# Another order of the block products in a Strassen-Winograd transformer layer, with weight buffers by a table and 512-token chunks

### Which function is being tuned?

```python
x = x + 0.5 * ffn(layernorm(x), w12, b12, w3, b3)
x = x + attention(layernorm(x), Wq, Wk, Wv, Wo)
x = x + 0.5 * ffn(layernorm(x), w12, b12, w3, b3)
# x: [4, 2048, 4096]; ffn: silu(x @ w12a + b) * (x @ w12b + b) @ w3 + b3, hidden width 4096
# attention: for every token, its 32 query heads against its 8 key heads (each repeated 4 times)
```

### What does the change do?

The products of a step go 5, 7, 1, 6, 4 (before: 5, 1, 6, 4, 7; the last step 5, 1, 7, 4, 6; in both the first step has 1 ahead of 5). A table gives each weight load the buffer whose last reader comes first in program order. Activations lie in chunks of 512 tokens with the 8 sub-chunks one after the other (before: of 256, the two halves of 512 tokens apart), so that a residual block moves in one transfer of 2048-byte pieces (before: two transfers of 1024-byte pieces), a gate block in 1024-byte pieces (before 512), and the attention's output in 512-byte pieces (before 4096). The sums of results move to other products: C22 behind product 6, C21 behind product 4. The code also has paths under `again` (the sums of another projection with the same weights); no projection sets it. The core of the diff:

```diff
+def slots(projs):
+
+    last = {"c": 7, "d": 4, "a": 1, "s1": 6, "b": 2, "s": 3}
+    busy = [(-1, None, None)] * NRAW
+    for q, p in enumerate(projs):
+        for b, j in p.loads:
+            k = min(range(NRAW), key=lambda i: busy[i][0])
+            p.slot[(b, j)] = k
+            p.before[(b, j)] = busy[k][1:]
+            prev = busy[k]
+            n = 1 if prev[1] is None else prev[1].nth[prev[2]] + 1
+            p.nth[(b, j)] = n
+            busy[k] = (10000 * q + p.at[(last[b], j)].s, p, (b, j))
+    return [(b[1].nth[b[2]]) for b in busy]
...
-            order = (1, 5, 4, 6, 7) if j == 0 else ((5, 1, 7, 4, 6) if j == p.J - 1
-                                                   else (5, 1, 6, 4, 7))
+            if j == 0:
+                order = (1, 5, 7, 6, 4)
+            elif p.again:
+                order = (5, 1, 7, 6, 4)
+            else:
+                order = (5, 7, 1, 6, 4)
...
-            for b in (("a", "c", "d") if j == 0 else ("c", "d", "a")):
+            for b in (("a", third, "d") if j == 0 else (third, "d", "a") if not p.again
+                      else (third, "a", "d")):
                 p.loads.append((b, j))
...
-                names = [("U2", j), ("U4", j)]
-                if j == p.J - 1:
-                    names += [("U3", j), ("C22", j), ("C21", j)]
-            elif u.i == 7 and j != p.J - 1:
-                names = [("U3", j), ("C22", j), ("C21", j)]
+                names = [("U2", j), ("U4", j), ("U3", j), ("C22", j)]
+            elif u.i == 4:
+                names = [("C21", j)]
...
-            p.dxT2r, p.dxT4, p.dxT2, p.dxT3 = ndx + 7, ndx + 8, ndx + 12, ndx + 16
+            p.dxT2r, p.dxT3, p.dxT4, p.dxT2 = ndx + 7, ndx + 11, ndx + 12, ndx + 16
...
+            if i < 3:
+                return xs[k][:, 2048 * i:2048 * i + 2048].rearrange("p (c n) -> p c n", c=8)
+            kq, t = (i - 3) // 2, (i - 3) % 2
+            return xs[k][:, 6144 + 4096 * kq:10240 + 4096 * kq].rearrange(
+                "p (c t n) -> p c t n", c=8, t=2)[:, :, t]
...
             def raw_load(g, n):
                 p, (b, j) = loads[n]
-                m = n - NRAW
-                if m >= 0:
-                    q, (c, i) = loads[m]
+                q, before = p.before[(b, j)]
+                if q is not None:
+
+                    c, i = before
                     if c == "c":
                         g.wait_ge(mm, q.at[(7, i)].mm1)
+                    elif c == "s1":
+                        g.wait_ge(mm, q.at[(6, i)].mm1)
+                        g.wait_ge(dS, q.at[(7, i)].S)
                     elif c == "d":
                         g.wait_ge(mm, q.at[(4, i)].mm1)
                     elif c == "a":
                         g.wait_ge(mm, q.at[(1, i)].mm1)
                         g.wait_ge(dS, q.at[(7, i)].S)
-                        g.wait_ge(dS, q.at[(6, i)].S)
+                        if not q.again:
+                            g.wait_ge(dS, q.at[(6, i)].S)
                     elif c == "b":
...
-                                for e in range(2):
-                                    sy.dma_start(
-                                        out=rbuf(b.r)[:, 512 * e:512 * e + 512].rearrange(
-                                            "p (t c) -> p t c", t=2),
-                                        in_=ressrc[p.name][b.h, b.T].rearrange(
-                                            "p (k t c n) -> p k t c n", k=2, t=2, c=8)[:, e, :, b.j]
-                                    ).then_inc(rld[b.r], 16)
+                                sy.dma_start(
+                                    out=rbuf(b.r).rearrange("p (k n) -> p k n", k=2),
+                                    in_=ressrc[p.name][b.h, b.T].rearrange(
+                                        "p (k c n) -> p k c n", k=2, c=8)[:, :, b.j]
+                                ).then_inc(rld[b.r], 16)
...
                                     out=gatedst[p.name][b.h, b.T].rearrange(
-                                        "p (k t c n) -> p k t c n", k=2, t=2, c=8
-                                    )[:, b.j % 2, :, b.j // 2],
-                                    in_=gbuf(b, 2).rearrange("p (t c) -> p t c", t=2)
+                                        "p (k c n) -> p k c n", k=2, c=8)[:, b.j % 2, b.j // 2],
+                                    in_=gbuf(b, 2)
                                 ).then_inc(yst[b.y], 16)
...
-                        out=xn["wo"][kh, T].rearrange("p (k t n) -> p k t n", k=2, t=2)[:, :, tt],
+                        out=xn["wo"][kh, T].rearrange("p (k t n) -> p k t n", k=16, t=2)[:, :, tt],
                         in_=xs[(0, 4)[tq % 2]][:, 4096 * kh:4096 * kh + 4096].rearrange(
-                            "p (k n) -> p k n", k=2)
+                            "p (k n) -> p k n", k=16)
...
                 if u.i == 6:
-                    z1, z5 = zb[ZB1], zb[(ZB5A, ZB5B)[j % 2]]
+                    z1, z5, z7 = zb[ZB1], zb[(ZB5A, ZB5B)[j % 2]], zb[ZB7]
                     v.wait_ge(dZ, u.Z)
+                    v.wait_ge(aev, p.at[(1, j)].ev1)
                     v.tensor_add(z[:, :], z1[:, :], z[:, :]).then_inc(dU, 1)
                     v.wait_ge(dU, p.U[("U2", j)])
                     v.wait_ge(zst[ZB1], 16 * p.st1[j])
                     v.tensor_add(z1[:, :], z[:, :], z5[:, :]).then_inc(dU, 1)
-                if (u.i == 7 and j != p.J - 1) or (u.i == 6 and j == p.J - 1):
-                    z6, z7, z5, z4 = zb[ZB6], zb[ZB7], zb[(ZB5A, ZB5B)[j % 2]], zb[ZB4]
-                    v.wait_ge(dZ, u.Z)
-                    v.wait_ge(dU, p.U[("U4", j)])
-                    v.tensor_add(z7[:, :], z6[:, :], z7[:, :]).then_inc(dU, 1)
+                    v.tensor_add(z7[:, :], z[:, :], z7[:, :]).then_inc(dU, 1)
                     v.wait_ge(dU, p.U[("U3", j)])
                     v.tensor_add(z5[:, :], z7[:, :], z5[:, :]).then_inc(dU, 1)
-                    v.tensor_add(z4[:, :], z7[:, :], z4[:, :]).then_inc(dU, 1)
+                if u.i == 4:
+                    v.wait_ge(aev, u.ev1)
+                    v.wait_ge(dU, p.U[("U3", j)])
+                    v.tensor_add(z[:, :], zb[ZB7][:, :], z[:, :]).then_inc(dU, 1)
...
+                sub_blocks(v, 2, p.dxT2r)
+
                 v.tensor_sub(block4(4), block4(4), block4(3)).then_inc(dX, 1)
                 sub_blocks(v, 3, p.dxT4)
-                sub_blocks(v, 2, p.dxT2)
```

More of the change, by code:

```diff
@@ L32, with __init__ @@
 class Proj:
-    def __init__(self, name, J, kind, ln, scale=1.0):
+    def __init__(self, name, J, kind, ln, scale=1.0, again=None):
         self.name, self.J, self.kind, self.ln, self.scale = name, J, kind, ln, scale
+        self.again = again
+        self.s2name = again or name
+def slots(projs):
[11 more added lines that the diff above has]
+    return [(b[1].nth[b[2]]) for b in busy]
 def plan():
@@ L39, in plan @@
              Proj("qkv", 12, "qkv", True), Proj("wo", 8, "res", False, 1.0),
-             Proj("w12C", 16, "gate", True), Proj("w3C", 8, "res", False, 0.5)]
-    n = dict(mm=0, ev=0, S=0, L=0, Z=0, U=0, F=0, a1=0, a2=0, raw=0, k=0, pst=32, s2=0)
+             Proj("w12C", 16, "gate", True),
+             Proj("w3C", 8, "res", False, 0.5)]
+    n = dict(mm=0, ev=0, S=0, U=0, F=0, a1=0, a2=0, k=0, pst=32, s2=0)
     zst = [0] * 6
@@ L72, in plan @@
             p.loads.append(("s", j))
[L73 to L77, removed]
+        p.slot, p.before, p.nth = {}, {}, {}
+        loads += [(p, key) for key in p.loads]
         for s, u in enumerate(p.units):
@@ L92, in plan @@
                 u.L = 4 * (u.k + 1)
-            if u.i in (5, 6, 7, 3):
+            if u.i in (5, 6, 7, 3) and not (p.again and u.i == 6):
                 n["S"] += 1
@@ L137, in plan @@
         for j in range(p.J):
-            n["s2"] += 1
+            if not p.again:
+                n["s2"] += 1
             p.s2[j] = n["s2"]
@@ L147, in plan @@
             j = u.j
-            last6 = u.i == 6 and j == p.J - 1
-            if (u.i == 7 and j != p.J - 1) or last6:
-                names = [("C22", 1, 1, (ZB5A, ZB5B)[j % 2]), ("C21", 1, 0, ZB4)]
+            if u.i == 6:
+                names = [("C22", 1, 1, (ZB5A, ZB5B)[j % 2])]
+            elif u.i == 4:
+                names = [("C21", 1, 0, ZB4)]
             elif u.i == 2:
@@ L156, in plan @@
                 names = []
-            for m, (nm, h, T, zb) in enumerate(names):
+            for nm, h, T, zb in names:
                 b = Block()
@@ L196, in plan @@
             p.by.setdefault(b.w, []).append(b)
-    return projs, loads
+    ends = slots(projs)
+    return projs, loads, ends
 def build_program():
     nc = bass.Bass("TRN2", target_bir_lowering=False)
-    projs, loads = plan()
-    nloads = len(loads)
+    projs, loads, ends = plan()
     xin = nc.dram_tensor("xin", [2, 2, 128, 8192], F32, kind="ExternalInput").ap()
@@ L218, in build_program @@
           for k in ("w12A", "w3A", "qkv", "wo", "w12C", "w3C")}
```

(83 more changed lines are left out.)

60 lines of the change are left out of this document (27 added, 33 removed).

### Where does the old version spend its time?

The page is one execution under the profiler, slowest core; times in us unless marked ns, Lnnn a source line. Parts: engine busy times, 40 slices in busy tenths (PEclk is TensorE's granted clock), DMA queues, the critical chain, the costliest instruction groups (busy, mean ns, idle before and its releaser), DMA issues.

```text
span 4388.0 us, 71415 instructions; the slowest of 8 cores (4364.9 to 4388.0 us)
## 1 busy us (share of the span) xinstructions
PE 3422.2 (78%) x25248; PEld 2445.4 (56%) x25248; DVE 2555.0 (58%) x3004; ACT 1493.0 (34%) x3299; POOL 206.7 (5%) x424
## 2 busy tenths in 40 slices
PE   4688888984887738989874588773889988958977
PEld 2455665773555515666664355561666666846656
DVE  3655556766455666555655554566655557766566
ACT  3233333552333522222333133341333334523334
POOL 0000000000000000000001000000000000000000
PEclk8799999997998968999775799896999999978988
DMA  8355556894567984666885456797555558867788
GB/s 145 88 129 135 137 137 169 204 210 148 139 165 204 228 198 109 145 142 163 206 209 180 151 141 171 198 242 175 131 136 135 132 131 215 221 169 174 184 236 239
DMA packets 273307, 743.00 MB, mean 169 GB/s; under 512 B 22336, under 2 KB 177984, under 8 KB 214848
## 3 DMA queue, kind: packets, MB, share of 16 engines
q0 software_dynamic: 51264, 381.80, 44.1%
q1 hardware_dynamic: 221696, 356.63, 23.8%
HBM read 841.21 MB, written 207.62 MB: 239 GB/s over the span
## 4 chain that ended last, share of the span: by engine, by line
PE 52%; DMA 27%; DVE 10%; issue 5%; ACT 4%; SPq 1%; DVEq 0%; ACTq 0%; another core or an unknown queue 0%; POOL 0%; POOLq 0%
PE bk L771 31%; PE bk L870 19%; DMA raw<-w 7%; DMA xs<-x 4%; DMA raw<-wqkv 2%; DMA raw<-wo 1%; DMA xs<-xin 1%; DMA xs<-qd 1%; ACT fin L1045 1%; DMA xs<-xn_w3C 1%; DVE raw L1113 1%; DMA xn_w3A<-fin 1%; DVE xs L1168 1%; DVE xs L1170 1%; DVE xs L1208 1%
## 5 line engine op out<-in xcount | busy, mean ns | idle before, releaser
L870 PE MATMUL bk<-xs,raw 128*128 128x512 f16 x4352 | 1050.1, 403 | 344.9 <-DMA raw<-w 146.2
L870 PEld LDWEIGHTS bk<-xs,raw 128*128 128x128 f16 x4352 | 442.9, 103 | 912.6 <-issue 481.1
L771 PE MATMUL bk<-xs,wlb 128*128 128x256 f16 x5440 | 698.1, 284 | 88.2 <-ACT e1b L1008 88.1
L771 PE MATMUL bk<-xs,wla 128*128 128x256 f16 x5440 | 684.1, 280 | 104.4 <-ACT e1a L1008 104.4
L771 PE MATMUL bk<-xs,raw 128*128 128x256 f16 x4896 | 625.0, 279 | 59.8 <-DVE wlb L1082 50.6
L771 PEld LDWEIGHTS bk<-xs,wlb 128*128 128x128 f16 x5440 | 549.6, 102 | 191.0 <-issue 105.1
L771 PEld LDWEIGHTS bk<-xs,wla 128*128 128x128 f16 x5440 | 542.6, 100 | 200.5 <-issue 120.3
L771 PE MATMUL bk<-xs,wsum 128*128 128x256 f16 x3264 | 420.6, 281 | 256.4 <-DVE xs L1173 151.3
L771 PEld LDWEIGHTS bk<-xs,raw 128*128 128x128 f16 x4896 | 489.7, 100 | 142.3 <-issue 62.6
L771 PEld LDWEIGHTS bk<-xs,wsum 128*128 128x128 f16 x3264 | 326.5, 100 | 322.5 <-issue 264.3
L1107 DVE TENSOR_TENSOR raw<-raw 128x4096 f16<-128x4096 f16 x68 | 155.8, 2292 | 567.3 <-PE bk L771 531.5
(11 more groups left out here) (118 smaller groups left out, 3409.9 us busy)
## 6 DMA issues: line engine op xcount, KB each, us to landing
raw<-w POOLq DMA_DIRECT2D x192, 1024.0 KB, 12.1
raw<-wqkv POOLq DMA_DIRECT2D x48, 1024.0 KB, 12.5
raw<-wo POOLq DMA_DIRECT2D x32, 1024.0 KB, 13.3
s_w12A<-wsum SPq DMA_DIRECT2D x16, 1024.0 KB, 5.0
raw<-s_w12A POOLq DMA_DIRECT2D x16, 1024.0 KB, 8.1
x<-fin SPq DMA_DIRECT2D x64, 256.0 KB, 3.6
x<-xs SPq DMA_DIRECT2D x64, 256.0 KB, 4.4
xs<-x POOLq DMA_DIRECT2D x8, 2048.0 KB, 36.4
```

The lines of the kernel that those rows point to most:

```text
L771: r = t.matmul(ps, wt[:, woff + 128 * c:woff + 128 * c + 128], mv[:, 256 * c:256 * c + 256], start=(first and c == 0), stop=(c == 7), skip ...
L870: r = t.matmul(ps, W[:, o:o + 128], xb[:, kk, :, c], start=(kk == 0 and c == 0), stop=(kk == 1 and c == 7))
```

### How fast was the old version?

| | before |
|---|---|
| time, median of 3 runs (lowest to highest) | 4391.95 us (4380.57 to 4450.34) |
| profiled execution: time, span of the slowest core | 4389.57 us, 4388.0 us |
| PE matmul busy | 3422.2 us (78%) |
| VectorE, ScalarE, GpSimd busy | 2555.0 us (58%), 1493.0 us (34%), 206.7 us (5%) |
| granted TensorE clock, mean of the core | 0.885 |
| weights' DMA queue (GpSimd), share of 16 engines | 381.80 MB, 44.1% |
| the other queue (SyncE), share of 16 engines | 356.63 MB in 221696 packets, 23.8% |
| chain that ended last | PE 52%, DMA 27%, DVE 10%, issue 5%, ACT 4% |

### Did it help?

New time over old: 1.0605, so slower.

The changed kernel is slower: 4707.9 us median of 4 runs (4649.93 to 4760.3) against 4395.88 us; the ratio is 1.0605, 95% interval 1.0539 to 1.0672. I had predicted 4205 us.

The account below looks back on a forecast made before the run. The prediction took first groups to be bound by TensorE, with one stall a step; 278 us saved plus 30 from larger transfers minus 120 given back made 188 us saved, so 4205 us, range 4110 to 4325.

Parts of the forecast that it names:

- The stall on block a: First groups: TensorE's 55 waits for block a's load, 201 us, plus 77 us slower matmuls behind, would go nearly whole.
- The late sums: VectorE's additions ending some 2 us after product 4 delay ScalarE and product 5's evictions: 1.5 to 2.5 us in 62 steps.
- Larger pieces of residual and gate transfers: Transfers in pieces of twice the size may save some 30 us where DMA is busiest; an estimate without a row.
- The pressure that the new order adds: After product 6, VectorE's weight preparation and additions run late, ScalarE's finishing operations wait; about 120 us given back.
- The strongest way to no gain: Late sums stall products 5 and 7 by 4 us or more, clock falls; 62 steps give back some 260 us, about 4345 us.

### Why was the prediction wrong?

**The main cause of the measured outcome** is that the store of the weight sum c + d - a holds the one sum buffer `wsum` too long. The sum is written there for product 6 and stored from there, and the next c + d must be in it before product 5 of the next step. In the new order only one product (4, 7.07 us) lies between 6 and 5, before it were two, and the table releases a weight load at the end of product 1, 0.5 us ahead of this store. Beside that load the store takes 12.2 us (median in w12A) where it took 5.0 before. VectorE's waits that end with the store add up to 785 us; a part of them it would have waited for product 6 anyway, and its idle time ahead of c + d is 875 us, against 485 us when nothing waits for the store, so that 390 us are the store's. The 485 us are from a kernel that reads the same store from another buffer, so that nothing waits on `wsum`, and whose output is not the layer's. It took 4272.02 us (one execution) instead of 4649.93, 378 us less, which is more than the whole slowdown, and TensorE waited 196 us instead of 519 for prepared weights. With the store only issued earlier the kernel took 4305.39 us, and with the buffers in turn, so that in the steps looked at no load starts beside the store, 4296.32 us.

The kernel before had the rows for this: the three loads of a step, the store of a sum, and the store's median in w12A.

```profile
290.58 1.63 POOL L585 DMA_DIRECT2D raw<-w  x3 [38.40 <-PE bk L771]
...
311.13 0.39 SPq L693 DMA_DIRECT2D s_w12A<-wsum  x1
...
s_w12A<-wsum SPq DMA_DIRECT2D x16, 1024.0 KB, 5.0
```

**Neither part does it alone.** Against the kernel before (about 4390 us), the table alone gives 4131.09 us, some 260 us less; the order with the layout, buffers in turn, 4296.32, some 95 us less; both 4649.93, some 260 us more. The order without the layout was not run. The layout alone makes no difference (0.9983, interval 0.9951 to 1.0015).

Point by point:

- *The stall on block a, 201 us of waits and 77 us of slow matmuls, goes.* Right. No wait for raw weights is left in the changed kernel. With the table alone in the old order the first groups (products 5, 7, 1, 6 and 4 of every step) shrank by 2447.3 - 2184.3 = 263 us, near the 278 us that were predicted. I had put this down to order and table together; either is enough, as the new order with the buffers in turn has no such wait either.
- *The late sums give back 1.5 to 2.5 us a step, about 120 us.* About right as an amount. With the hold of the sum buffer gone, the new order's first groups take 2327.5 us against 2184.3 with the old order and the table: 143 us, or 2.3 us a step. A part of it is seen in a step as 2.37 us of waiting for evictions behind ScalarE's finishing operations, and slow matmuls behind them. Over the whole spans these two kernels differ by 141 us: 82 us are busy time of TensorE (3393.6 against 3311.9 us) and 59 us idle time. That the difference is due to the late sums was not shown. Putting these operations one product later, on top of the earlier store, cut TensorE's waits for evictions from 295 to 186 us without a gain (4308.83 us for 4305.39), as the store of the sum was then issued later; so how the 143 us divide between ScalarE and VectorE stays open.
- *Larger pieces of residual and gate transfers bring 30 us.* Wrong: the term had no row behind it, and the layout alone, with 25% fewer packets, made no difference.
- *The pressure that the new order adds lies with VectorE and ScalarE alone.* This is the step that failed. My list of what the new order puts under pressure had the engines and left out a buffer: `wsum` is written for product 6, stored, and written again for product 5, and the order 5, 7, 1, 6, 4 cuts the products between 6 and 5 from two to one. The missing term is 2735.7 - 2327.5 = 408 us in the first groups, 6.6 us a step (the changed kernel against the one that reads the store from another buffer). In the trace before, the store was issued at 311.13, over 20 us behind the loads of 290.58, and this one took 4.1 us. No wait for it showed there, since it ended before it was needed.
- *The strongest way to no gain is a larger stall by the late sums, with a time of 4345 us.* It had neither the mechanism nor the size: the time was 4649.93 us, and the hold of the sum buffer made it.

That a load slows a store on another queue goes with what the Trainium skill describes: by "DMA: Bandwidth & Descriptors", section "Issuing engines are not separate DMA queues", transfers issued by SyncE and by GpSimd run on the same 16 DMA engines and interleave. The traces agree: the same 1024 KB store took 4.1 us with no load beside it (table alone), 12.2 us with one in the changed kernel. And where the Trainium skill's "Perfetto Trace Analysis", section "Optimization Strategy", says of a gap that repeats on the engine that should be saturated that it "can mean there isn't enough SBUF/PSUM for the next tile to be allocated", the gap that returns here in most steps (5.8 us in the step shown; VectorE waited for the store in 52 steps) is of this kind: one buffer for sums that an outgoing transfer still reads.

### What carries over to other kernels?

Before reordering work, list for each buffer with a single copy every reader, outgoing DMA transfers among them, and measure in the old trace how far the last reader ends ahead of the next write; the new order must leave more than that reader takes when a neighbouring transfer shares the engines with it. Choosing buffers by "first free" moves the start of loads, and what a load starts beside matters as much as how early it starts: the same table was worth 260 us in the old order and cost 350 us in the new one. Test the parts of such a change one by one, since two parts that each help can hurt together.

### What did the runs show of the hardware?

- A store of 1024 KB from SBUF, issued on SyncE's queue, took 4.1 to 5.1 us (medians in w12A) with no weight load issued beside it, 10.8 us with a load issued 2 us ahead and a second one 5 us behind it, and 12.2 to 13.1 us with a load issued 0.5 us ahead. A load reads 2 MB of f32 and writes 1 MB of f16. I had not expected a neighbour to cost a store more than its own length.
- 25% fewer packets at the same bytes (221696 to 167424) did not change the time (ratio 0.9983), although in some of the page's 40 slices of that kernel the DMA engines were busy 80% and more.
- An idle stretch of 5.8 us of TensorE was followed by a granted clock of 0.50, and 16 matmuls took 3.57 us instead of 1.91; behind a gap of only 2.37 us, 24 matmuls took 4.45 us instead of 2.78, at a granted clock of 0.56 over the 3 us from 327 us.
